# Two attentions with masked values stationary, probabilities moving, denominators by a product with the mask, and contexts left with channels on partitions

### What does this kernel compute?

```python
# routed block (L0_ffn)
normed = _ln(hidden_states, g1, b1)
scores = sigmoid(normed @ Wr + br)
attn_mask = the round(0.15 * l) tokens of each image with the lowest scores
q, kk, v = (normed @ W + b, split into heads, for q, k, v)
probs = softmax(q @ kk.T / sqrt(dh))
ctx = (probs @ v).reshape(b, l, d)
attn_out = ctx @ Wo + bo
w = scores / (sum(scores, axis=1) + 1e-06)
pooled = einsum('bl,bld->bd', w, normed)
mix_out = (normed + scores[..., None] * pooled[:, None, :]) @ Wm + bm
h = hidden_states + where(attn_mask[..., None], attn_out, mix_out)
# rotary block (L1_attn)
q, k, v = split_heads(x @ w_qkv.T); q, k = rope(q * scale), rope(k)
out = (softmax(q @ k.T) @ v).reshape(B, N, C) @ w_proj.T + b_proj
```

### Which lines change?

The masked values become the stationary operand and the transposed probabilities the moving one, so that the context comes out with channels on partitions: groups 0 and 2 of three heads on partitions 0 to 47, groups 1 and 3 on 64 to 111. The output weights are laid out to match, with zero rows between. The denominators come from a product of the value mask with the probabilities, already spread over the channels; VectorE takes their reciprocal, multiplies, and writes the context where the next product reads it. The sums over probabilities, the transposes back, their ScalarE copies and the fillers behind the first pair go. The order of stages is written out by hand, the padding is set by GpSimd ahead of the layer norm, and the mixer's merge products come before those of the context.

```diff
+        self.vb = [m.sb(f"vb{u}", [K3, 2, GS, ROW_B]) for u in range(2)]
+        self.ctxT = m.sb("ctxT", [P, 2, TOK])
+        self.prepared = m.sem("prepared")
+    def prepare(self, pool):
+        for u, vb in enumerate(self.vb):
+            if u > 0:
+                pool.wait_ge(self.prepared, u)
+            pool.memset(vb[:, :, :, W3:], 0.0).then_inc(self.prepared, 1)
+        pool.wait_ge(self.prepared, 2)
+        pool.memset(self.ctxT[DH:P], 1.0).then_inc(self.prepared, 1)
+        pool.wait_ge(self.prepared, 3)
...
             def weigh(p):
                 pe.wait_ge(p_copied, p + 1)
-                pe.wait_ge(vb_done, p + 1)
-                if p >= 1:
-                    pe.wait_ge(cx_done, p)
-                for g in range(GS):
-                    cols = slice(g * W3, (g + 1) * W3)
-                    pe.matmul(ps_c[0:ROW_B, cols], probT[u][:, g, 0:ROW_B], vb[u][:, 0, cols], start=True, stop=True)
-                    last = pe.matmul(ps_c[ROW_B:PROWS, cols], probT[u][:, g, ROW_B:PROWS], vb[u][:, 1, cols],
-                                     start=True, stop=True)
+                if p >= 2:
+                    pe.wait_ge(c_done, p - 1)
+                by_half = probT[u][:].rearrange("c (a b i) t -> c b a (i t)", a=2, b=2)
+                for b in range(2):
+                    at, n = b * ROW_B, CROWS_OF[b]
+                    pe.matmul(ps_c[u][at:at + n, CCOLS:2 * CCOLS], vmask[:, 0:n], by_half[:, b], start=True, stop=True)
+                pe.wait_ge(vb_done, p + 1)
+                for a in range(2):
+                    for i in range(2):
+                        for b in range(2):
+                            at, n, g = b * ROW_B, CROWS_OF[b], 2 * a + b
+                            col = a * PAIR + i * POS
+                            last = pe.matmul(ps_c[u][at:at + n, col:col + POS], vb[u][:, i, g, 0:n], probT[u][:, 2 * g + i, :],
+                                             start=True, stop=True)
-            def turn_back(p, u):
-                if p >= PAIRS - 2:
-                    warm_up(pe, ps_s[0], ident, 2)
-                ...
-                for h in range(2):
-                    last = pe.transpose(ps_t[:, h * PROWS:(h + 1) * PROWS], cx[u][:, h * DH:(h + 1) * DH],
-                                        ident[0:PROWS, 0:PROWS])
-            skewed([scores_and_values, turn, weigh, turn_back])
+            values(0); warm_up(pe, ps_s[1], ident, 2)
+            scores(0); scores(1); values(1); turn(0); scores(2); turn(1); scores(3); weigh(0)
+            turn(2); weigh(1); values(2); turn(3); values(3); weigh(2); weigh(3)
...
-                dve.tensor_reduce(den[u][:], prob[u][:], AX_X, ALU.add).then_inc(den_done, 1)
-                dve.reciprocal(rden[u][:], den[u][:]).then_inc(rden_done, 1)
-                dve.tensor_tensor(cx[u][:] ..., ps_c[:, 0:D] ..., rden[u][:] ..., ALU.mult).then_inc(cx_done, 1)
+            def normalise(p):
+                dve.wait_ge(pv_mm, p + 1)
+                dve.reciprocal(rden[u][:], ps_c[u][:, CCOLS:2 * CCOLS].rearrange("c (a t) -> c a t", a=2)).then_inc(rden_done, 1)
+                dve.wait_ge(rden_done, p + 1)
+                dve.tensor_tensor(ctxT[0:CROWS, :, p * PAIR:(p + 1) * PAIR], ps_c[u][:, 0:CCOLS] ...,
+                                  rden[u][:], ALU.mult).then_inc(c_done, 1)
...
-            skewed([center_and_mask, sums_and_values, normalise], extras(dve) if extras else ())
+            mask_values(0); totals()                  # totals, ranked, pooled: routed block only
+            ops.mask_keys(dve, k, 1, 2); center(0); center(1); ops.mask_keys(dve, k, 1, 3)
+            mask_values(1); center(2); ranked(); center(3); pooled()
+            normalise(0); normalise(1); mask_values(2); mask_values(3); normalise(2); normalise(3)
...
 (merge of the routed block, TensorE)
-            wait_all(pe, att_done)
             ...
+            for t in range(TILES):                    # the mixer's products first
+                for hh in range(2):
+                    last = pe.matmul(ps_mix[t][:, 0:D], mixT[0:rows, hh, t * TP:(t + 1) * TP], W["mix"][0:rows, hh, :], ...)
+            wait_all(pe, att_done)
+            for t in range(TILES):
+                for hh in range(2):
+                    last = pe.matmul(ps_ctx[t][:, 0:D], ops.ctxT[0:rows, hh, t * TP:(t + 1) * TP], W["ctx"][0:rows, hh, :], ...)
```

More of the change, by code:

```diff
@@ L102 @@
 GS = HEADS // H3
+W3 = H3 * HD
+CROWS = ROW_B + W3
+CROWS_OF = (ROW_B, W3)
 KEEP = max(1, round(0.15 * POS))
@@ L222, in early_weights @@
         "msk": second.group("msk", k=([DH, HH], A["kmask"]), v=([K3, D], A["vmask"])),
-        "mrg": second.group("mrg", w=([DH + 1, 2, 2, D], A["ffn_om_w"])),
+        "mrg": second.group("mrg", ctx=([CROWS + 1, 2, D], A["ffn_o_w"]), mix=([DH + 1, 2, D], A["ffn_m_w"])),
         "fln2": second.group("fln2", gb=([DH, 2, 2], A["ffn_gb2"])),
@@ L238, in late_weights @@
                      swap=([DH, DH], A["rot_swap"])),
-        "prj": weights.group("prj", w=([DH, 2, D], A["proj_w"]), b=([TP, D], rows("proj_b", TP))),
+        "prj": weights.group("prj", w=([CROWS, 2, D], A["proj_w"]), b=([TP, D], rows("proj_b", TP))),
         "gat": weights.group("gat", w=([TH, THIRDS, EXPERTS], A["gate_w"]), b=([TP, EXPERTS], rows("gate_b", TP)),
@@ L1331, in mask_keys, with attention @@
             self.masks["k"][:].unsqueeze(1).unsqueeze(3).to_broadcast([DH, 2, HH, POS]), ALU.mult).then_inc(self.kb_done[h], 1)
-def attention(nc, ctx, tag, ident, ops, k, q, w_v, ctxT, after, extras):
+def attention(nc, ctx, tag, ident, ops, k, q, w_v, after, extras):
     with ExitStack() as bank_ctx:
@@ L1344, in attention @@
         kb, feat3, kb_done, feat3_done = ops.kb, ops.feat3, ops.kb_done, ops.feat3_done
+        vb, ctxT = ops.vb, ops.ctxT
         prob = [m.sb(f"prob{u}", [PROWS, HEADS, POS]) for u in range(2)]
[L1346 to L1349, removed]
+        top = [m.sb(f"top{u}", [PROWS, HEADS]) for u in range(2)]
+        rden = [m.sb(f"rden{u}", [CROWS, 2, PAIR]) for u in range(2)]
+        probT = [m.sb(f"probT{u}", [K3, 2 * GS, POS]) for u in range(2)]
         ps_s = [banks.ps(f"ps_s{u}", [PROWS, BANK]) for u in range(2)]
         ps_p = [banks.ps(f"ps_p{u}", [K3, BANK]) for u in range(2)]
-        ps_c = banks.ps("ps_c", [PROWS, BANK])
+        ps_c0 = banks.ps("ps_c0", [CROWS, BANK])
         ps_v = [banks.ps(f"ps_v{u}", [K3, BANK]) for u in range(2)]
[L1354 to L1367, removed]
+        ps_c = [ps_c0, banks.ps("ps_c1", [CROWS, BANK])]
+        qk_mm, top_done, sub_done, exp_done, rden_done = m.sems("qk_mm top_done sub_done exp_done rden_done")
+        p_turned, p_copied, v_mm, vb_done, pv_mm, c_done = m.sems("p_turned p_copied v_mm vb_done pv_mm c_done")
+        CCOLS = 2 * PAIR
         @run_on(nc.gpsimd)
@@ L1377, in _, with scores @@
         def _(pe):
-            def scores(p, u):
+            def scores(p):
+                u = p % 2
                 if p == 0:
@@ L1391, in scores, with values @@
                 last.then_inc(qk_mm, 1)
-            def values(p, u):
+            def values(p):
+                u = p % 2
                 if p >= 2:
@@ L1406, in values, with turn @@
                 last.then_inc(v_mm, 1)
-            def turn(p, u):
+            def turn(p):
+                u = p % 2
                 pe.wait_ge(exp_done, p + 1)
@@ L1412, in turn, with weigh @@
                 for g in range(GS):
-                    last = pe.transpose(ps_p[u][:, g * PROWS:(g + 1) * PROWS], prob[u][:, g * H3:(g + 1) * H3, :],
+                    last = pe.transpose(ps_p[u][:, g * P:g * P + PROWS], prob[u][:, g * H3:(g + 1) * H3, :],
                                         ident[0:PROWS, 0:PROWS])
                 last.then_inc(p_turned, 1)
-            def weigh(p, u):
-                if p == PAIRS - 1:
-                    warm_up(pe, ps_s[0], ident, 2)
+            def weigh(p):
+                u = p % 2
@@ L1431, in weigh @@
-                last.then_inc(pv_mm, 1)
-            def turn_back(p, u):
-                if p >= PAIRS - 2:
[L1435 to L1438, removed]
-                for h in range(2):
-                    last = pe.transpose(ps_t[:, h * PROWS:(h + 1) * PROWS], cx[u][:, h * DH:(h + 1) * DH],
-                                        ident[0:PROWS, 0:PROWS])
-                last.then_inc(c_turned, 1)
-                if p == PAIRS - 1:
-                    warm_up(pe, ps_s[0], ident, 2)
@@ new lines, in weigh @@
+                last.then_inc(pv_mm, 1)
+            wait_all(pe, after["values"])
+            values(0)
+            wait_all(pe, after["banks"])
+            warm_up(pe, ps_s[1], ident, 2)
+            scores(0)
+            scores(1)
+            values(1)
+            turn(0)
+            scores(2)
+            turn(1)
+            scores(3)
+            weigh(0)
+            turn(2)
+            weigh(1)
+            values(2)
+            turn(3)
+            values(3)
+            weigh(2)
```

(137 more changed lines are left out.)

7 lines of the change are left out of this document (removed).

### Where does the old version spend its time?

How to read it: one execution, slowest core, us unless ns; L and a number is a source line. 1 busy time by engine, 2 the same in 40 slices (tenths; PEclk the granted TensorE clock), 3 DMA queues, 4 the chain that set the end, 5 groups by cost and what they waited for, 6 DMA issues and landing times. The chain is left out here.

```text
span 340.5 us, 4448 instructions; the slowest of 8 cores (334.4 to 340.5 us)
## 1 busy us (share of the span) xinstructions
PE 288.0 (85%) x1557; PEld 203.1 (60%) x1557; DVE 242.6 (71%) x401; ACT 160.2 (47%) x323; POOL 132.8 (39%) x86
## 2 busy tenths in 40 slices
PE   8896999999799867949666667987989899999697
PEld 7453668687666633514222236666868767886476
DVE  0867999981434799999999985587340479548873
ACT  2858994800055595835545541713234132445230
POOL 0000347540022899989999911611030044001100
PEclk9979899999996799996999999997878999999999
DMA  7876920000005899586899000000000000000000
GB/s 148 189 177 168 223 62 27 25 15 0 0 2 49 199 256 235 122 193 124 121 220 227 8 0 2 0 3 0 2 1 0 0 2 0 3 2 0 2 0 26
DMA packets 19021, 24.12 MB, mean 71 GB/s; under 512 B 4579, under 2 KB 16878, under 8 KB 18904
## 3 DMA queue, kind: packets, MB, share of 16 engines
q1 hardware_dynamic: 19000, 23.84, 31.5%
HBM read 23.50 MB, written 0.33 MB: 70 GB/s over the span
## 5 line engine op out<-in xcount | busy, mean ns | idle before, releaser
L1182 POOL TENSOR_TENSOR mb_bu<-mb_du,mb_b_row 128x864 f32<-128x864 f32 x31 | 63.0, 2062 | 2.6 <-DMA mb_b_row<-bc_scratch 1.6
L999 PE MATMUL mb_ps_y<-mb_prod,ident 128*128 128x512 f32 (+1 forms) x88 | 39.0, 567 | 24.3 <-DVE mb_prod L1239 24.2
L428 PE MATMUL tok_ring<-tok_wts,tok_stem_pt 120*96 120x288 f32 (+1 forms) x160 | 43.7, 428 | 3.9 <-DVE tok_wts L676 3.7
L999 PEld LDWEIGHTS mb_ps_y<-mb_prod,ident 128*128 128x128 f32 x88 | 15.9, 198 | 46.2 <-DVE mb_prod L1239 34.4
L595 POOL TENSOR_TENSOR tok_wts<-tok_wts,tok_coords_b 96x576 f32<-96x576 f32 x7 | 22.0, 3144 | 49.2 <-DVE tok_wts L670 49.2
L1231 DVE TENSOR_TENSOR_SCAN mb_hs<-mb_hs,mb_bu 128x864 f32<-128x864 f32 x21 | 40.9, 1946 | 0.0
L428 PEld LDWEIGHTS tok_ring<-tok_wts,tok_stem_pt 120*96 120x96 f32 (+1 forms) x160 | 26.4, 171 | 18.3 <-issue 5.2
L1112 ACT ACTIVATE mb_hs<-mb_free,mb_a_neg 128x288 f32<-128x288 f32 x48 | 20.1, 474 | 21.6 <-DVE mb_prod L1239 18.6
L1112 ACT ACTIVATE mb_hs<-mb_delta,mb_a_neg 128x288 f32<-128x288 f32 x45 | 20.2, 493 | 12.3 <-DVE mb_prod L1239 10.0
L544 ACT ACTIVATE tok_wts<-tok_coords_b,tok_pix_xy 120x576 f32<-120x576 f32 x35 | 24.7, 773 | 0.0
L1239 DVE TENSOR_TENSOR mb_prod<-mb_hs,mb_c_row 128x864 f32<-128x864 f32 x22 | 23.3, 1057 | 0.8
(11 more groups left out here) (349 smaller groups left out, 573.7 us busy)
## 6 DMA issues: line engine op xcount, KB each, us to landing
mb_b_row<-bc_scratch SPq DMA_DIRECT2D x32, 144.0 KB, 7.6
mb_c_row<-bc_scratch SPq DMA_DIRECT2D x32, 144.0 KB, 7.5
tok_coords_b<-offset_scratch SPq DMA_DIRECT2D x7, 540.0 KB, 8.0
w_exp_w<-in_e_w SPq DMA_DIRECT2D x6, 384.0 KB
tok_w_dcn<-in_dcn_w SPq DMA_DIRECT2D x1, 1152.0 KB, 9.9
w_mlp_w<-in_ffn_w SPq DMA_DIRECT2D x2, 576.0 KB
tok_patches<-in_patches SPq DMA_DIRECT2D x6, 168.0 KB, 4.7
w_inp_w<-in_in_w SPq DMA_DIRECT2D x1, 576.0 KB
```

Of the source, the lines that this page charges most:

```text
L428: return pe.matmul(ps_smp[n % 2][h][:, 0:HALF_SMP], stem_pt[0:rows, n, k, :], wts[n % HAT_RING][0:rows, k, h * HALF_SMP:(h + 1) * HALF_SMP ...
L999: last = pe.matmul(ps_y[:, at_cols], ident[:], flat(x)[:, at_cols], start=n == 0, stop=n == UNITS - 1)
L1182: pool.tensor_tensor(bu[n % RING][:], du[d][:], b_row[n % ROW_RING][:].unsqueeze(1).to_broadcast([P, DT, TOK]), ALU.mult).then_inc(bu_done, 1)
```

### What were the times without the change?

| what | value |
|---|---|
| median of 3 runs | 341.46 us (341.44 to 342.06) |
| profiled execution: its own time, span | 341.82 us, 340.5 us |
| spans of the 8 cores | 334.4 to 340.5 us; cores 0 and 5 at 340.2 and 340.5, the others at 335.4 or less |
| mean granted TensorE clock, cores 0 and 5 | 0.95 and 0.945; the others 0.964 to 0.975 |
| TensorE / VectorE / ScalarE / GpSimd busy | 85% / 71% / 47% / 39% of the span |
| chain that ended last | PE 24%, DVE 11%, issue 1%, ACT 1% of the span |

### What happened to the run time?

Faster: a run takes 1.1% less time than it did.

| what | before | after |
|---|---|---|
| median | 341.45 us (4 runs, 341.27 to 342.06) | 340.12 us (4 runs, 337.37 to 356.12) |
| ratio to before | | 0.9894, interval 0.9865 to 0.9923 |
| profiled execution: own time, span | 341.82 us, 340.5 us | 337.37 us, 336.1 us |
| spans of the 8 cores | 334.4 to 340.5 us | 330.0 to 336.1 us |

Two of the four executions after were disturbed by a lower clock on most cores of a die; the ratio leaves them out and stands for about 337.8 us. The changed kernel is 1.1% faster, 3.6 us.

A forecast was written before the change was run, and what follows sets the result against it. VectorE was taken to stay the bound in both attentions. Gains of 6.6 us (routed) and 0.5 us (rotary) from the kernel before gave 334.4 us; 1.6 us added for half clock made 336.0 us, range 331.5 to 341.0.

The forecast's parts named there:

- The end points of its sum: Routed block: centring ends near 229.4 us, VectorE's remaining work at 237.4, merge products at 239.5 in place of 246.1.
- the same VectorE sum: Rotary attention: the routed block's VectorE sum without pooling, ending near 295.2 us against the projection's start at 295.69.
- each tail: End of both attentions, after the last scores are centred, where TensorE weighs, transposes back and fills.
- The 1.6 us: Added to 334.4 us for half clock remaining or returning while TensorE idles before the products that end each tail.
- a possible 4: Possible half-clock loss in us before the products ending each tail; half was to be counted on one core.
- the same end: Routed block: merge products forecast to end at 239.5 us in place of 246.1, a gain of 6.6 us.

### Why the prediction held, and where its steps missed

**The outcome.** The changed kernel takes 0.9894 of the time before, 337.8 us for 341.45; 336.0 us was predicted, in a range of 331.5 to 341.0. The same kernel measured a second time came to 0.9933 (0.9883 to 0.9983), so the gain is about 1%. Its main cause is the routed block: from its first query product to the end of its merge products it takes 25.03 us on every core, in place of 29.35 us at full clock, and three of eight cores before lost 1.2 to 2.6 us more there to half clock. Two parts make up the 4.3 us at full clock. The mixer's merge products fill TensorE's wait for the last normalisations: with these products put back behind that wait, the first merge product came 22.7 us after the first query product, and with 4.1 us of products at full clock the block would take 26.8, so they are worth 1.8 us. The other 2.5 us are the attention's own. The old arithmetic put into nearly the new order reached the first merge product after 24.73 us in place of 25.24, so some 0.5 us come from the order and 2.0 from the arithmetic. Those 2.0 us hold the dropped filler products too. On core 1 before, 1.9 us of fillers lie on the chain between 236.16 and 239.42 us, partly where TensorE would have waited anyway: what follows two of them (at 238.63 and 239.42 us) starts only after ScalarE's copies of the contexts end, at 238.49 and 239.36. No run takes the fillers out alone, so their share stays open.

**VectorE's new reciprocal and multiplication would cost more than the sum, the small reciprocal and the multiplication that go (1.15 us per pair).** Right: they take 1.36 us per pair. The reciprocal was put at 1.2 us, from two small ones of 8 and 12 elements that differ by 30 ns, 7.5 ns an element, and took 1.05; from 12 to 144 elements it is 6.2 ns an element. The multiplication was put at 0.28 us and took 0.31. The sum of 1.5 us per pair was 0.14 too high, so an attention gets 0.8 us more work on VectorE and not 1.4. The Trainium skill, VectorE: DVE Perf Modes, section "First, the fixed hardware budget", says that a reciprocal runs through iterative-divide operations with a repeat count of 8. The trace fits that: the reciprocal takes 3.5 times the 0.30 us of a copy of the same 112 by 144 elements.

**The routed block would gain 6.6 us, with VectorE the bound to the end.** The end points of its sum came out: the last centring ended 15.2 us after the first query product, as forecast, and the merge products ended 25.03 us after it where 25.3 was forecast. Against the core that was profiled before, 31.94 us, the gain was 6.9 us. The step that failed is to call this a gain at full clock: 2.6 us of those 31.94 were that core's own half-clock stretch, and five of the eight cores took 29.35, from which the gain is 4.3 us. Core 0 before, as slow as core 5 by its span (340.2 and 340.5 us), took 30.73 us. That VectorE stays the bound to the end missed too: from the last masking of values on, TensorE holds the chain. With a copy in place of each reciprocal, 0.75 us less four times over, the block gained just 0.6 us.

**The rotary attention would gain about nothing, 0.5 us, by the same VectorE sum.** It gained 0.0 us (28.54 to 28.52), on all cores. The number came near, the sum behind it did not hold: TensorE's values and transposes of the last pairs, not a VectorE sum, set when the last normalisations could start. Before the change already the chain ran through TensorE alone from 279.49 us to the projection at 289.92 (core 1). Two long reciprocals stand alone at the end of the changed block; as copies they give 1.35 us. The old arithmetic in nearly the new order took 29.84 us here, so the arithmetic gains 1.3 us that the order takes back.

**A stretch at half clock would remain or return before the products that end each tail, counted at 1.6 us.** The mechanism was right, at one of the two tails. In the rotary block TensorE waits 2.1 us for the last two normalisations, and behind that the projection took 3.9 to 4.2 us instead of 2.2 on 5 of 8 cores, and on three of them the fillers of the following norm 5.4 instead of 2.9. In the routed block no core fell, as the mixer's products stand in that wait. The size was too small: such a core loses 1.7 to 4.5 us, and the slowest core of the profiled execution was one of them, with the 1.7. The 1.6 us was called half of a possible 4, which is 2.0, and no row stood behind the 4. Over three executions with this wait of 2.1 us, 15 of 24 cores fell at the projection. With ten filler products in the gap none of 8 did and the projection took 1.97 us, and none of 8 did with copies for the reciprocals, where the wait was 0.8 us. Whether the whole kernel gains by the fillers isn't settled (0.9897 against 0.9933, overlapping intervals). The Trainium skill, TensorE: Matmul & The Clock Gate, section "What's actually happening", says that the gate is set by how busy the engine has been recently and that idleness is the throttled state; the runs agree, with 0 cores of 8 that fell when the gap was filled against 5 of 8 when it was idle.

**How the slowest core comes out.** Its span went from 340.5 to 336.1 us: 6.9 us less in the routed block, 1.7 less in the MLP's first products (9.44 to 7.75, both with a fall), 1.7 more at the projection, 0.5 more in the norm behind the merge, and a routed block that starts 2.0 us later (216.18 against 214.18). The start need not be the change's: the cores began it between 213.65 and 218.36 us before and between 213.43 and 216.18 after, with means of 214.9 and 214.7. That the forecast came within 2 us is luck in part. Its gain was read from a core that ran the stage at half clock (by core 0, 30.73 us, the same end would have given 5.4 us in place of 6.6), and neither the MLP's clock, the start of the stage nor the norm was in its sum.

### What carries over to other kernels?

Before a reduction and a small reciprocal are traded for a product and a reciprocal spread over the channels, price the reciprocal by its elements per partition: 144 of them in float32 cost 1.05 us where a copy costs 0.30 and 12 cost 0.23. Where a stage ends with TensorE waiting for VectorE, put TensorE work that doesn't depend on it into that wait: here it hid its own time (1.8 us) and kept the clock for what followed, and without it this second effect cost 2.0 to 3.6 us. With many cores, take the baseline of a stage from all of them, not from the slowest, whose rows hold its own half-clock stretches.

### What did the runs show of the hardware that was not expected?

A wait of 2.1 us on TensorE was followed by a fall of the granted clock from 2.4 to 1.2 GHz on 5 of 8 cores at the projection, in each of three executions, and on 8 of 8 at the merge when the mixer's products were put behind their wait. TensorE had not been idle before it: on core 0 of the changed kernel it was busy for 4.00 of the 4.00 us from 280 to 284, and the wait came then. Cores that run the same program with the same durations differ in it, and which ones fall changes from one execution to the next: cores 0, 2, 3, 5 and 7 in one, 0, 2, 3, 4 and 5 in the next.

VectorE and GpSimd held each other up when they ran together in the norm: on 16 of 40 cores a memset of GpSimd took about 208 ns and two operations of VectorE about 709 and 1230 ns, and on 24 the memset took about 275 ns and the same two about 366 and 1086.

A projection that reads 112 partitions in place of 96 took 2.21 us against 2.20 at full clock: the padding between the head groups cost TensorE nothing that shows. It cost VectorE about 0.5 us in the norm on some cores, where GpSimd sets it.
